# Graph attention on one core: the source logits are fetched ahead of the exponent, and each step gets two matmuls of zeros

### What is the reference?

```python
h = (x @ W).reshape(N, H, C)                 # H = 4 heads, C = 64
a_src = jnp.einsum('nhc,hc->nh', h, att_src)
a_dst = jnp.einsum('nhc,hc->nh', h, att_dst)
e = jax.nn.leaky_relu(a_src[src] + a_dst[dst], negative_slope=NEG_SLOPE)
m = jax.ops.segment_max(e, dst, num_segments=N)
p = jnp.exp(e - m[dst])
denom = jax.ops.segment_sum(p, dst, num_segments=N)
alpha = p / (denom[dst] + 1e-16)
out = jax.ops.segment_sum(alpha[:, :, None] * h[src], dst, num_segments=N)
```

### Which lines change?

ScalarE's order in an iteration becomes: copy the transposed one-hot (lag 1), copy the source logits (lag 2), exponent (lag 3). Before, the exponent stood ahead of the source logits. A new buffer of 128x512 zeros is filled once, and after each step's product TensorE multiplies it twice by the identity into a PSUM bank that nothing reads.

```diff
+        warm = st.sbuf("warm", [P, 2 * D], mybir.dt.float32r)
+        ps_warm = st.psum("ps_warm", [P, 2 * D])
...
             act.wait_ge(tables.loaded, tables.count)
-            steps(act, (1, 3, 2), (copy_turned, exponent, bring_source))
+            steps(act, (1, 2, 3), (copy_turned, bring_source, exponent))
...
             dve.tensor_copy(ident[:, :], a.ident[:, :]).then_inc(table_ready, 1)
+            dve.tensor_copy(warm[:, :], a.columns[:, 0:1].to_broadcast([P, 2 * D])).then_inc(table_ready, 1)
             dve.tensor_copy(table[:, :, 0, :], a.attention[:, :, :]).then_inc(table_ready, 1)
-            dve.wait_ge(table_ready, 2)
+            dve.wait_ge(table_ready, 3)
...
                 mm.then_inc(product_ready, 1)
-
-            pe.wait_ge(table_ready, 3)
+                for n in range(2):
+                    pe.matmul(ps_warm[:, :], ident[:, :], warm[:, :], start=True, stop=True)
+
+            pe.wait_ge(table_ready, 4)
```

### What did one profiled run look like?

The page is one execution under the profiler, slowest core; times in us unless marked ns, Lnnn a source line. Parts: engine busy times, 40 slices in busy tenths (PEclk is TensorE's granted clock), DMA queues, the critical chain, the costliest instruction groups (busy, mean ns, idle before and its releaser), DMA issues. The chain is left out here.

```text
span 4901.8 us, 86838 instructions
## 1 busy us (share of the span) xinstructions
PE 3541.1 (72%) x15317; PEld 2695.0 (55%) x15318; DVE 2715.5 (55%) x7981; ACT 1507.5 (31%) x3632; POOL 2514.8 (51%) x2504
## 2 busy tenths in 40 slices
PE   3766666669996569836770788888888888846583
PEld 1434344447775459835660566666666666626583
DVE  5333333338887745478992544444444444468455
ACT  1333333335553346522220122222222222212362
POOL 4777777745453533306775444444444444415442
PEclk6777777779997679969995555555555555555797
DMA  5333333330001333241000222222222222212446
GB/s 178 104 105 105 105 105 105 104 104 10 14 14 29 106 103 98 75 148 24 3 3 15 70 64 63 64 65 64 63 66 64 63 66 63 65 34 100 121 125 202
DMA packets 260085, 377.75 MB, mean 77 GB/s; under 512 B 94738, under 2 KB 194343, under 8 KB 259756
## 3 DMA queue, kind: packets, MB, share of 16 engines
q0 software_dynamic: 105312, 262.64, 18.8%
q1 hardware_dynamic: 144092, 112.44, 8.1%
q10 hardware_dynamic: 10608, 1.88, 0.3%
HBM read 295.16 MB, written 81.08 MB: 77 GB/s over the span
## 5 line engine op out<-in xcount | busy, mean ns | idle before, releaser
L458 POOL DMA_INDIRECT att_rows<-projected,att_picked x782 | 781.3, 999 | 845.4 <-SPq L2241 626.3
L563 PE MATMUL agg_part<-agg_rows,agg_hot 128*128 x1760 | 679.6, 526 | 322.6 <-ACT agg_rows L513 140.0
L2359 PE MATMUL att_part<-att_weighted,att_hot 128*128 128x260 f32 x1760 | 906.0, 670 | 1.9 <-DVE att_weighted L2308 1.9
L458 POOL DMA_INDIRECT agg_rows<-normed,agg_picked x782 | 744.3, 952 | 282.5 <-issue 213.0
L563 PEld LDWEIGHTS agg_part<-agg_rows,agg_hot 128*128 128x128 f32 x1760 | 399.7, 251 | 602.0 <-issue 550.9
L2342 PEld LDWEIGHTS att_ps_logit<-att_table,att_hot_turned 128*128 128x128 f32 x1760 | 408.0, 322 | 525.6 <-issue 525.6
L2342 PE MATMUL att_ps_logit<-att_table,att_hot_turned 128*128 x1760 | 444.4, 358 | 207.0 <-DVE att_z L2300 205.2
L2359 PEld LDWEIGHTS att_part<-att_weighted,att_hot 128*128 128x128 f32 x1760 | 516.4, 323 | 88.6 <-DVE att_weighted L2308 3.8
L513 ACT ACTIVATE agg_rows<-agg_rows,agg_group_weight 128x256 f32<-128x256 f32 x782 | 355.0, 501 | 666.6 <-DMA agg_rows<-normed,agg_picked 666.6
L535 DVE TENSOR_TENSOR sums<-sums,agg_part 128x257 f32 x440 | 186.5, 424 | 630.0 <-PE agg_part L563 628.0
L2288 DVE TENSOR_TENSOR att_z<-att_source,att_ps_logit 128x8 f32<-128x8 f32 x440 | 71.4, 162 | 639.0 <-ACT att_source L2262 635.8
(11 more groups left out here) (361 smaller groups left out, 6700.4 us busy)
## 6 DMA issues: line engine op xcount, KB each, us to landing
mix_experts_rows<-slots SPq DMA_DIRECT2D x110, 258.0 KB
mix_sum_got<-results SPq DMA_DIRECT2D x28, 896.0 KB
agg_rows<-normed,agg_picked POOLq DMA_INDIRECT x782, 2.8
att_rows<-projected,att_picked POOLq DMA_INDIRECT x782, 2.8
projected<-attention_sums SPq DMA_DIRECT2D x7, 910.0 KB
nodes<-x SPq DMA_DIRECT2D x7, 896.0 KB, 12.4
normed<-nodes SPq DMA_DIRECT2D x7, 896.0 KB, 5.5
conv_x_in<-x SPq DMA_DIRECT2D x49, 128.0 KB, 2.0
```

Of the source, the lines that this page charges most:

```text
L458: pool.indirect_dma_start(rows[:, half * U + u, g, 0:width], None, source, bass.IndirectOffsetOnAxis(picks.picked[:, at, u * GE + g:u * GE ...
L563: last_mm = pe.matmul(part[u % 2][:, :], hot[:, u % HOT, g, :], rows[:, ds(place, 1), g, :].rearrange("p o d -> p (o d)"), start=(g == 0), ...
L2359: mm = pe.matmul(part[u % 2][:, :], hot[:, u, g, :].bitcast(F32), weighted[:, u % WRING, g, :], start=(g == 0), stop=(g == GE - 1))
```

### What were the times without the change?

| what | before |
|---|---|
| measured time | 4909.5 us |
| profiled execution | 4903.62 us, span 4901.8 us |
| busy TensorE / VectorE / ScalarE / GpSimd | 72% / 55% / 31% / 51% |
| mean granted TensorE clock | 0.701 |

### What did the forecast say?

The prediction took the exponent ring to bound the attention stage at 3.7 us a step, then TensorE and its clock, about 2.9 us: 440 x (3.7 - 2.9) = 350 us saved, 4560 us, 8 times in 10 between 4440 and 4800.

### Faster or slower?

The edit saved 11.0% of the run time.

The changed kernel takes 4369.8 us (median of 3 runs, 4367.0 to 4372.7) against 4909.5 us: a ratio of 0.890, 95% interval 0.888 to 0.892. That is 540 us less. The profiled execution has a span of 4368.0 us and a mean granted clock of 0.843 (0.701 before).

What follows compares the result with a forecast made beforehand.

Steps and rivals of the forecast that it cites:

- The ring through the exponent sets the pace before: Attention stage: the exponent waits for the subtraction, ScalarE then copies source logits, VectorE idles 1.51 us; 3.71 us a step.
- Without the ring TensorE becomes the limit and its clock decides: Attention stage, new order: VectorE needs about 2.2 us, TensorE 4.1 us a step at the lower clock, 2.05 at 2.4 GHz.
- TensorE needs 3.22 us a step at the lower level: Attention stage: time from the first logit matmul to the product's end; with 0.86 us of zeros, 4.1 us a step.
- case on the slower side: Attention stage: clock stays at 0.50, zeros paid in full, 176 us more, 5085 us; chance of slower 0.13.
- The added columns bring the upper level: Attention stage: zeros raise TensorE's streaming share from about 53% to about 69% of a step; clock mostly at the upper level.
- estimate of the streamed share of a step: TensorE in the attention stage: streaming about 53% of a step (2,368 of 4,450 cycles), about 69% with the added columns.
- 2.9 us a step at the upper level: Attention stage: expected step with some clock falls and semaphore delays; 440 x (3.7 - 2.9) = 350 us saved.
- floor of 2.2 us: Attention stage: VectorE without its wait, 3.71 - 1.51 = 2.2 us; gathers no limit above 2.2 us, from the aggregation's 180 steps in 400 us.

### Why the prediction missed

**Main cause of the measured outcome.** Two limits lay close behind each other, and the change takes both away. ScalarE fetched the next source logits only after the exponent, which waits for VectorE's subtraction, and VectorE waited for that fetch: a ring of 3.69 us a step. With ScalarE's new order alone, and no zeros, the kernel takes 4545.3 us (ratio 0.925): the ring is gone, and TensorE, busy for all of the stretch of 2900 to 3600 us at the 1.2 GHz level, sets 2.86 us a step. The two matmuls of zeros bring its granted clock from 0.50 to 1.00 from about 2760 us to the end of the stage, and the step falls to 2.43 us, the time to 4369.8 us. So about 368 us come from the order (4545.3 against 4912.9 for the kernel before beside it) and 176 us more from the clock, with the cost of the zeros already paid. The zeros alone, in the old order, bring nothing (ratio 0.9994), though they raise the clock to 0.89.

**The ring through the exponent sets the pace before: right.** Without the exponent in the ring VectorE's wait for the source copy falls from 273.7 to 21.8 us in 700, and raising TensorE's clock from 0.50 to 0.89 with the ring in place changes nothing.

**Without the ring TensorE becomes the limit and its clock decides: right.** With the order alone it is busy 700 of 700 us at 0.50, and two added matmuls of only 8 columns lengthen the step from 2.86 to 3.28 us.

**TensorE needs 3.22 us a step at the lower level: mis-sized.** It needs 2.86 us. The forecast took the time from the start of the logit matmuls to the end of the product in a step with idle time around it, 1.16 us to the product's start and 2.06 us for the product. Back to back, with the order alone, the first part takes 1.37 us, and the next step's first matmuls start 1.49 us after the start of the product whose record lasts 2.06 us. The forecast's case on the slower side was mis-sized with it: with two matmuls of zeros and a clock that stays down, an estimate from the runs is 2.86 + 2 x 0.42 = 3.70 us, about the step of before, so some 4910 us, and not the 5085 us feared. One matmul of 512 zeros a step, which left the clock at 0.50, made 3.28 us of 2.86 and supports that sum; the case with two at the lower level did not occur.

**The added columns bring the upper level: it came, and more than expected, but the reasons given do not carry it.** The forecast had the clock "mostly" there, with falls; it was 1.00 in the whole stretch of 2900 to 3600 us. One reason was the aggregation, where TensorE runs nearly without a gap when at the lower level and the mean clock is 0.77. With the new order alone TensorE ran without any gap and stayed at 0.50, so a TensorE without gaps was no sign of the upper level. The other was an estimate of the streamed share of a step, whose 2,368 columns come out only if each float32 matmul of 260 columns is counted four times; the trace has two records for each, and no row joins such a share to a level. That the width of the added matmuls matters is shown (two of 8 columns a step left 0.50, two of 512 gave 1.00); that two are enough and one is not was not foreseen by any row, and in this the forecast had luck. The Trainium skill, in "TensorE: Matmul & The Clock Gate", section "What's actually happening", says that the default state is the throttled one and that activity releases it. The traces agree in that the clock was 1.00 with the wide zeros and back at 0.50 when they ended in the middle of the walk. Activity as the profile counts it did not release it, though: TensorE was busy in 700 of 700 us with the order alone, and with one matmul of 512 zeros too, and stayed at 0.50 both times.

**2.9 us a step at the upper level: the term that failed.** It lay 0.7 us above the floor of 2.2 us that the forecast had for VectorE and the gathers, for falls of the clock and semaphore delays, and no row gave those 0.7 us. The step measured 2.43 us, 0.23 us above that floor: the clock never fell in the stretch, and VectorE's waits for other engines were 0.25 us a step. 440 x (2.9 - 2.43) = 207 us covers the miss of 190 us. A better floor could have been read from the stage's own rows: a gather takes 999 ns on GpSimd and about 0.30 us of issue before it, 782 of them in 440 steps, so 782 x 1.30 / 440 = 2.31 us. The row of the aggregation that the forecast used gives 2.2 us because its gathers are shorter (952 ns).

**What sets the 2.43 us now stays open.** It is not the amount of TensorE's work: a third matmul of zeros in each step left the step at 2.43 us and the time at 4364.5 us. GpSimd's own work would fill 2.31 us of it, with 44 us in 700 of waits for a freed place. VectorE is busy 1.78 us a step (513.96 us over 288) and has an issue gap of about 0.4 us ahead of its weighing; the other 0.25 us are waits, and of the 52.3 us in 700 ahead of its addition of the source logits 21.8 are for ScalarE's copy and 16.7 for TensorE's logit matmuls. So a third candidate is a chain of waits from VectorE's subtraction over TensorE and ScalarE back to VectorE: ScalarE waited for TensorE's transposes in 286 of 288 steps, 188.8 us in all. No run here decides between the three.

### What carries over to other kernels?

When one limit is taken away, size the next one from its starts in a stretch where it runs without a gap, or from start to start, and not from the span of an isolated burst, which holds its pipeline's end. In these runs zeros on TensorE were worth their time only where they changed the granted clock and TensorE was the limit: two a step brought nothing with the ring in place, one a step cost 187 us in the new order, and two saved 176 us. An allowance for "delays" should come from a row, or else be given as the range and not as the centre.

### What did the runs show of the hardware beyond that?

With ScalarE's new order and no zeros, TensorE was busy in every microsecond from 2800 to 3900 us and stayed at the 1.2 GHz level throughout. One added matmul a step more or less moved the kernel by 362 us: 4732.2 us with one of 512 columns, 4369.8 us with two. With two of them in the old order TensorE was busy only 483 of 700 us and the granted clock was 0.89; so here the profile's busy share says little of the clock in either direction.

In this kernel the level has to be held: when the zeros ended in the middle of the walk, the clock was 1.00 up to 3260 us, 0.81 over the next 20 us and 0.50 after that, and the step went from 2.43 to 2.86 us.

Two matmuls of 8 columns a step, each with its own weight load, lengthened the step from 2.86 to 3.28 us at the lower level: 0.21 us each, half of one with 512 columns (0.42 us). The Trainium skill, in "TensorE: Matmul & The Clock Gate", section "Wait — 56ns, not 53.3ns?", gives 426.7 ns from start to start for 512 columns at the lower level. The 0.42 us by which one such matmul lengthens the step here (3.28 against 2.86 us) agree with it.
